# ViT tower on one core: the tokenizer's gate dot products as TensorE matmuls over column groups, with a mask and a sum on VectorE

### What is the reference?

```python
for _ in range(3):
    cur, h, v, d = _dwt2(cur)
    details.append((h, v, d))
aw = sigmoid(cur.reshape(B, -1) @ Wa + ba)
rec = cur * aw[:, :, None]
for (h, v, d), (Wd, bd) in zip(reversed(details), det_params):
    flat = stack([h, v, d], axis=1).reshape(B, -1)
    w = softmax(flat @ Wd + bd, axis=-1)              # 3 gates for each image
    rec = _idwt2(rec, h * w[:, 0], v * w[:, 1], d * w[:, 2])
```

### Which lines change?

The weights of each level stand as they were loaded: for image row i and column j, three outputs side by side. A matmul takes 32 columns' weights (96 of them, three for each column) as the stationary operand and the same 32 columns of all eight images (256) as the moving one, and accumulates all column groups and all bands of a level in one bank. Its result has a product for every pair of a weight's column and an image's column; a mask (`picks`, a new small constant) keeps the pairs of equal columns, a reduction sums them, and a last multiplication spreads the result over the three outputs in `dots`. The matmul with ones behind it is the same. The order of VectorE's and TensorE's work ahead of it is changed as shown.

```diff
+JG = 32
+    picks = np.zeros((3 * JG, JG + 3), f)
+    picks[:, :JG] = np.repeat(np.eye(JG), 3, axis=0)
+    picks[:, JG:] = np.tile(np.eye(3), (JG, 1))
...
+                sp.dma_start(picks[:, :], dram["c_picks"]).then_inc(s["tok_w_in"], 16)
...
@@ VectorE
                 dve.wait_ge(s["lo_done"], 4)
+                nc.vector.tensor_tensor(d1[:, :, 0, :], ...)
                 nc.vector.tensor_tensor(a1[:, :, :], ...)
-                nc.vector.tensor_tensor(d1[:, :, 0, :], ...)
-                nc.vector.tensor_tensor(d1[:, :, 1, :], ...)
-                nc.vector.tensor_tensor(d1[:, :, 2, :], ...)
                 dve.wait_ge(s["a1_done"], 1)
                 nc.vector.tensor_tensor(lh2[:, 0, :, :], ...)
                 nc.vector.tensor_tensor(lh2[:, 1, :, :], ...)
+                nc.vector.tensor_tensor(d1[:, :, 1, :], ...)
+                nc.vector.tensor_tensor(d1[:, :, 2, :], ...)
-                for b in range(B):
-                    for k in range(3):
-                        nc.vector.tensor_tensor_reduce(products(), d1[:, b, :, :], w3v[:, :, :, k], 1.0, 0.0, ALU.mult,
-                                                       ALU.add, dots[:, 3 * b + k:3 * b + k + 1]).then_inc(s["dots_done"], 1)
                 dve.wait_ge(s["c2_done"], 2)
                 nc.vector.tensor_tensor(lh3[:, 0, :, :], ...)
                 nc.vector.tensor_tensor(lh3[:, 1, :, :], ...)
-                (the same loops for c2 with w2v, c3 with w1v, and c3 with wa)
+                def own_columns(to, pairs, pick):
+                    nc.vector.tensor_tensor(to, pairs.rearrange("p (b j) -> p b j", b=B), rep(pick, 1, B), ALU.mult).then_inc(s["own_done"], 1)
+                for level, pairs in enumerate((bank[2], kvbank[:, 0, :], kvbank[:, 1, :])):
+                    dve.wait_ge(s["pairs_ps"], level + 1)
+                    own_columns(own[:, level, :, :], pairs[0:3 * JG, 0:B * JG], picks[:, 0:JG])
+                dve.wait_ge(s["pairs_ps"], 4)
+                own_columns(owna[:, :, :], bank[0][0:JG, 0:B * JG], ident[0:JG, 0:JG])
+                dve.wait_ge(s["own_done"], 4)
+                nc.vector.tensor_reduce(sums[:, :, :], own[:, :, :, :], AX.X, ALU.add).then_inc(s["sums_done"], 1)
+                nc.vector.tensor_reduce(dots[0:JG, 72:80], owna[:, :, :], AX.X, ALU.add).then_inc(s["dots_done"], 1)
+                dve.wait_ge(s["sums_done"], 1)
+                nc.vector.tensor_tensor(dots[0:3 * JG, 0:72].rearrange("p (n k) -> p n k", k=3), rep(sums..., 2, 3),
+                                        rep(picks[:, JG:JG + 3], 1, 3 * B), ALU.mult).then_inc(s["dots_done"], 1)
@@ TensorE
+                def pair_columns(to, w, x, start, stop):
+                    return nc.tensor.matmul(to[0:w.shape[-1], 0:B * JG], w, x, start=start, stop=stop)
+                def level3(k):
+                    pe.wait_ge(s["d1_done"], k + 1)
+                    for j in range(0, P, JG):
+                        ins = pair_columns(bank[2], wd3[:, k, 3 * j:3 * j + 3 * JG], d1[:, :, k, j:j + JG], k == 0 and j == 0, k == 2 and j + JG == P)
+                    return ins
+                pe.wait_ge(s["tok_w_in"], 16 * 13)
+                level3(0)
                 for g in range(2):
                     pe.wait_ge(s["lh2_done"], g + 1)
                     nc.tensor.matmul(kvbank[:, g, :], mat("haar2"), lh2[:, g, :, :], ...)
+                level3(1)
                 pe.wait_ge(s["lh3_done"], 2)
                 nc.tensor.matmul(bank[0][0:64, :], mat("haar3", 64), lh3[:, :, :, :], ...)
-                pe.wait_ge(s["dots_done"], 24 + 24 + 32)
+                level3(2).then_inc(s["pairs_ps"], 1)
+                pe.wait_ge(s["tok_zero"], 3)
+                pe.wait_ge(s["c2_done"], 2)
+                (4 pair_columns of wd2 with c2, 2 of wd1 with c3 behind c3_done, 1 of wa with c3; each level adds 1 to pairs_ps)
+                pe.wait_ge(s["dots_done"], 2)
                 nc.tensor.matmul(bank[1][:, 0:80], ones, dots[:, :], start=True, stop=True).then_inc(s["dots_ps"], 1)
```

More of the change, by code:

```diff
@@ L131, in _shape_constants @@
     far = np.full((1, H1), MASKED, f)
-    return {"c_mats": m, "c_rope_q": rope_q, "c_rope_k": rope_k, "c_buckets": hot, "c_masked": far}
+    picks = np.zeros((3 * JG, JG + 3), f)
+    picks[:, :JG] = np.repeat(np.eye(JG), 3, axis=0)
+    picks[:, JG:] = np.tile(np.eye(3), (JG, 1))
+    return {"c_picks": picks, "c_mats": m, "c_rope_q": rope_q, "c_rope_k": rope_k, "c_buckets": hot, "c_masked": far}
 def rep(ap, axis, n):
@@ L274, in vit_tower_kernel @@
         c3 = sb("c3", [64, 2, B, 32], scope=tok)
-        junk = sb("junk", [P, 2, 3, P], scope=tok)
+        picks = sb("picks", [3 * JG, JG + 3], scope=tok)
+        own = sb("own", [3 * JG, 3, B, JG], scope=tok)
+        owna = sb("owna", [JG, B, JG], scope=tok)
+        sums = sb("sums", [3 * JG, 3, B], scope=tok)
         dots = sb("dots", [P, 80], scope=tok)
@@ L282, in vit_tower_kernel @@
         f3 = sb("f3", [64, 2, B], scope=tok)
-        names = ("tok_w_in tok_zero lo_done a1_done d1_done lh2_done c2_ps c2_done lh3_done c3_ps c3_done dots_done "
+        names = ("tok_w_in tok_zero lo_done a1_done d1_done lh2_done c2_ps c2_done lh3_done c3_ps c3_done pairs_ps own_done sums_done dots_done "
                  "dots_ps logit_done exp_done w_step w_done scaled c3_scaled c2_scaled un3_ps un3_done a2_done un2_ps un2_done a1_new "
@@ L367, in _ @@
                 dve.wait_ge(s["lo_done"], 4)
+                nc.vector.tensor_tensor(d1[:, :, 0, :], lohi[:, :, 0, 0, :], lohi[:, :, 0, 1, :], ALU.subtract).then_inc(s["d1_done"], 1)
                 nc.vector.tensor_tensor(a1[:, :, :], lohi[:, :, 0, 0, :], lohi[:, :, 0, 1, :], ALU.add).then_inc(s["a1_done"], 1)
-                nc.vector.tensor_tensor(d1[:, :, 0, :], lohi[:, :, 0, 0, :], lohi[:, :, 0, 1, :], ALU.subtract).then_inc(s["d1_done"], 1)
-                nc.vector.tensor_tensor(d1[:, :, 1, :], lohi[:, :, 1, 0, :], lohi[:, :, 1, 1, :], ALU.add).then_inc(s["d1_done"], 1)
-                nc.vector.tensor_tensor(d1[:, :, 2, :], lohi[:, :, 1, 0, :], lohi[:, :, 1, 1, :], ALU.subtract).then_inc(s["d1_done"], 1)
                 dve.wait_ge(s["a1_done"], 1)
@@ L374, in _ @@
                 nc.vector.tensor_tensor(lh2[:, 1, :, :], a1[:, :, 0::2], a1[:, :, 1::2], ALU.subtract).then_inc(s["lh2_done"], 1)
[L376 to L389, removed]
-                for b in range(B):
-                    for k in range(3):
-                        nc.vector.tensor_tensor_reduce(products(), d1[:, b, :, :], w3v[:, :, :, k], 1.0, 0.0, ALU.mult,
-                                                       ALU.add, dots[:, 3 * b + k:3 * b + k + 1]).then_inc(s["dots_done"], 1)
+                nc.vector.tensor_tensor(d1[:, :, 1, :], lohi[:, :, 1, 0, :], lohi[:, :, 1, 1, :], ALU.add).then_inc(s["d1_done"], 1)
+                nc.vector.tensor_tensor(d1[:, :, 2, :], lohi[:, :, 1, 0, :], lohi[:, :, 1, 1, :], ALU.subtract).then_inc(s["d1_done"], 1)
                 dve.wait_ge(s["c2_done"], 2)
@@ L396, in _ @@
                 nc.vector.tensor_tensor(lh3[:, 1, :, :], c2[0:64, 0, :, 0::2], c2[0:64, 0, :, 1::2], ALU.subtract).then_inc(s["lh3_done"], 1)
[L397 to L401, removed]
                 dve.wait_ge(l0_in, l0_all)
@@ L405, in _ @@
                 nc.vector.bn_aggr(mvc[:, :], statc[:, :]).then_inc(c["aggr"], 1)
[L406 to L413, removed]
+                dve.wait_ge(s["tok_w_in"], 16 * 13)
+                dve.wait_ge(s["tok_zero"], 3)
+                def own_columns(to, pairs, pick):
[9 more added lines that the diff above has]
+                dve.wait_ge(s["sums_done"], 1)
+                nc.vector.tensor_tensor(dots[0:3 * JG, 0:72].rearrange("p (n k) -> p n k", k=3), rep(sums[:, :, :].rearrange("p l b -> p (l b)"), 2, 3),
+                                        rep(picks[:, JG:JG + 3], 1, 3 * B), ALU.mult).then_inc(s["dots_done"], 1)
                 dve.wait_ge(c["rstd"], 1)
@@ L484, in _ @@
                     nc.tensor.matmul(kvbank[:, g, :], mat("haar2"), lh2[:, g, :, :], start=True, stop=True).then_inc(s["c2_ps"], 1)
+                level3(1)
                 pe.wait_ge(s["lh3_done"], 2)
                 nc.tensor.matmul(bank[0][0:64, :], mat("haar3", 64), lh3[:, :, :, :], start=True, stop=True).then_inc(s["c3_ps"], 1)
-                pe.wait_ge(s["dots_done"], 24 + 24 + 32)
+                level3(2).then_inc(s["pairs_ps"], 1)
+                pe.wait_ge(s["tok_zero"], 3)
+                pe.wait_ge(s["c2_done"], 2)
+                for g in range(2):
+                    for j in range(0, 64, JG):
+                        ins = pair_columns(kvbank[:, 0, :], wd2[:, g, 3 * j:3 * j + 3 * JG], c2[:, g, :, j:j + JG], g == 0 and j == 0, g == 1 and j > 0)
+                ins.then_inc(s["pairs_ps"], 1)
+                pe.wait_ge(s["c3_done"], 1)
+                for g in range(2):
+                    ins = pair_columns(kvbank[:, 1, :], wd1[:, g, :], c3[:, g, :, :], g == 0, g == 1)
```

(3 more changed lines are left out.)

### What does the profiler show before the change?

One profiled execution on the slowest core, in us unless ns is written; L12 is line 12 of the kernel. 1 busy time (PEld: TensorE's weight loads), 2 busy tenths in 40 slices (PEclk: granted clock), 3 DMA queues, 4 the chain that ended last, 5 costly groups with the idle time before them and its releaser, 6 DMA issues. The chain is left out here.

```text
span 824.8 us, 11714 instructions
## 1 busy us (share of the span) xinstructions
PE 639.1 (77%) x3738; PEld 513.0 (62%) x3738; DVE 504.2 (61%) x1454; ACT 286.9 (35%) x664; POOL 217.5 (26%) x191
## 2 busy tenths in 40 slices
PE   0253699899774029999994485999999977999997
PEld 0021466667444029999994364778777856888786
DVE  4977455655414005554464487677667774799796
ACT  0000011111122015555452143455555553465563
POOL 1023334434312704446553732000001030000000
PEclk9655699988865559999998699899999998799999
DMA  8003800000000275654442200000000000000001
GB/s 298 11 0 142 273 1 2 0 0 0 0 1 1 99 228 139 188 154 137 138 155 94 77 27 2 1 2 0 0 0 0 0 2 1 1 0 27 14 14 51
DMA packets 34061, 46.98 MB, mean 57 GB/s; under 512 B 4066, under 2 KB 27316, under 8 KB 33896
## 3 DMA queue, kind: packets, MB, share of 16 engines
q1 hardware_dynamic: 32424, 42.31, 16.0%
q0 software_dynamic: 1600, 4.21, 1.6%
HBM read 34.89 MB, written 9.50 MB: 54 GB/s over the span
## 5 line engine op out<-in xcount | busy, mean ns | idle before, releaser
L1680 ACT ACTIVATE prob<-sx,low 128x129 f32<-128x129 f32 (+1 forms) x128 | 56.8, 446 | 49.9 <-DVE low L1508 49.9
L2143 PE MATMUL bank<-w,yt 128*128 128x256 f32 x256 | 60.3, 380 | 0.9 <-DVE yt L2010 0.7
L1508 DVE CUSTOM_DVE_ANT_0 sx<-bank,toeplitz 128x129 f32<-128x129 f32 (+1 forms) x128 | 38.3, 355 | 27.1 <-issue 19.0
L227 PE MATMUL bank<-w2h,htl 128*108 128x256 f32 x192 | 54.3, 283 | 0.0
L229 PE MATMUL bank<-w2h,hth 128*108 128x256 f32 x192 | 53.8, 280 | 0.0
L228 PE MATMUL bank<-w2l,hth 128*108 128x256 f32 x192 | 53.8, 280 | 0.0
L2143 PEld LDWEIGHTS bank<-w,yt 128*128 128x128 f32 x256 | 47.7, 189 | 9.2 <-DVE yt L2010 2.3
L222 POOL TENSOR_TENSOR w1l<-w,w1h 128x2048 fp32r<-128x2048 f32 x7 | 32.5, 4640 | 77.1 <-ACT w1h L219 77.1
L1202 ACT ACTIVATE hraw<-kvbank,b1t 128x324 f32<-128x324 f32 x64 | 33.9, 532 | 51.8 <-PE kvbank L229 47.0
L227 PE MATMUL kvbank<-xeh,w1l 128*128 128x324 f32 x128 | 43.1, 336 | 5.3 <-POOL w1l L222 2.7
L219 DVE CAST hth<-hraw 128x324 fp32r<-128x324 f32 x64 | 34.0, 540 | 14.3 <-ACT hraw L1202 13.5
(11 more groups left out here) (403 smaller groups left out, 1890.0 us busy)
## 6 DMA issues: line engine op xcount, KB each, us to landing
w<-in_L_ffn_W SPq DMA_DIRECT2D x16, 1024.0 KB, 7.9
xe<-expert_in SPq DMA_DIRECT2D x8, 324.0 KB
expert_in<-zrow SPq DMA_DIRECT2D x10, 256.0 KB
xrow<-in_x SPq DMA_DIRECT2D x2, 1024.0 KB, 7.6
xrow<-hrow SPq DMA_DIRECT2D x4, 512.0 KB
w<-in_L_ffn_w SPq DMA_DIRECT2D x2, 1024.0 KB, 8.6
out<-xrow SPq DMA_DIRECT2D x8, 256.0 KB
expert_out<-ys SPq DMA_DIRECT2D x8, 216.0 KB
```

The source lines that it names most:

```text
L227: nc.tensor.matmul(to, wl, xh, start=start, stop=False)
L1508: ins = nc.vector.tensor_tensor_reduce(sx[i][:, at:at + n], bank[1 + i][:, at:at + n], toeplitz[:, h, at:at + n], -0.125, 3e38, ALU.add, A ...
L1680: ins = nc.scalar.activation(prob[:, h, at:at + n], sx[i][:, at:at + n], ACT.Exp, bias=low[:, i, t:t + 1], scale=-1.0, accum_out=total[slo ...
L2143: ins = nc.tensor.matmul(bank[2 + t][:, 0:D], yt[p % 2][:, m, P * t:P * t + P], w2[:, m, :], start=False, stop=(m == KF - 1))
```

### How fast was the old version?

| what | value |
|---|---|
| median of 3 runs | 823.62 us (821.22 to 825.57) |
| profiled execution: its own time, and its span | 826.67 us, 824.8 us |
| granted TensorE clock over the span | 0.874 of full speed |
| stretch 0 to 20 us: PE busy, DVE busy | 0.10 us, 9.49 us |
| stretch 20 to 46.5 us: PE busy, DVE busy, granted clock | 5.27 us, 26.47 us, 0.62 |
| stretch 46.5 to 70 us: PE busy, DVE busy, granted clock | 12.08 us, 17.87 us, 0.57 |
| stretch 100 to 150 us: PE busy, DVE busy, granted clock | 45.73 us, 26.43 us, 0.95 |

### Did it help?

Faster: a run takes 1.6% less time than it did.

The changed kernel takes 810.72 us (median of four runs, 809.74 to 812.80); the kernel before 824.60 us (median of four runs, 821.22 to 826.03). The ratio is 0.9843, with a 95% interval of 0.9816 to 0.9869: about 13.9 us faster. The profiled executions have spans of 824.8 and 809.5 us.

What follows compares the result with a forecast made beforehand. VectorE's passes bound the stage before, TensorE's queue and a VectorE tail after: 16.7 + 3.8 + 3.0 + 9.5 = 33 us, plus 2.0 us, puts the ones matmul near 35 us, 12 us earlier; 811.5 us, range 806 to 818.

Steps and rivals of the forecast that it cites:

- All later work hangs behind that matmul, so the saving reaches the end nearly whole.: From the matmul with ones to the kernel's end: time saved ahead of it should reach the end nearly whole.
- The queue on TensorE as the new limit: Ahead of the matmul with ones: 19 added 256-column matmuls share one queue with three Haar matmuls, then a VectorE tail.
- TensorE's start, by the landing of the last small load: Start of TensorE's queue: the new small load lands near 16.7 us, the first detail band being ready by then.
- first four of the nineteen 256-column matmuls, at the lower clock: Start of TensorE's queue: four matmuls at the lower clock, 0.94 us each, 3.8 us, to about 20.5 us.
- three Haar matmuls: In TensorE's queue after the first four matmuls: 0.85 to 1.2 us each, 3.0 us in the sum.
- the other fifteen, at the higher clock: Rest of TensorE's queue: fifteen 256-column matmuls at 0.63 us each, 9.5 us, once the clock has risen.
- tail on VectorE: Between TensorE's queue and the matmul with ones: last mask, a 768-element reduction, two small passes, 2.0 us.
- The strongest way to the other side: TensorE's queue: moving operand fed at half speed, clock low; ones matmul near 60 us, kernel about 836 us; slower: 0.03.

### Why was the prediction right?

The forecast was 811.5 us, in a range of 806 to 818 us; the kernel takes 810.72 us, against 824.60 before.

**The main cause.** The gain is the departure of VectorE's 80 multiply-and-sum passes from the only chain in that stage. They ran without a gap from 20.28 to 47.11 us, with 1.2 us of other VectorE work among them, and the matmul with ones waited for the last. Now that matmul starts at 31.95 us, 15.16 us earlier, and the span is 15.3 us shorter. With the new order of VectorE's first operations alone and all passes left in place the kernel took 825.03 us (ratio to before 1.0006, 0.9988 to 1.0023). With only the finest level's 24 passes moved to TensorE the matmul with ones came at 36.32 us, 10.79 us earlier, and the kernel took 814.40 us.

**"All later work hangs behind that matmul, so the saving reaches the end nearly whole."** Right: 15.16 us at the matmul with ones, 15.15 us at the block boundary, 15.3 us at the end; and 10.79 us with 10.8 us for the finest level alone. The medians show 13.9 us, within the scatter of the runs. It is no law of this program: when the twelve matmuls of the finest level were run twice, the matmul with ones came 4.82 us later than in the changed kernel and the block boundary 3.48 us later, because matmuls between the two then ran at TensorE's higher clock (one took 1.14 instead of 1.97 us).

**The queue on TensorE as the new limit.** Right: in the trace its nineteen new matmuls and three Haar matmuls follow each other without a gap from 15.95 to 30.0 us. Doubling the twelve matmuls of the finest level moved the matmul with ones from 31.95 to 36.77 us, which TensorE with slack would not show.

**The terms of the sum.** The forecast put the matmul with ones near 35 us, and it came at 31.95:

| term | forecast | measured |
|---|---|---|
| TensorE's start, by the landing of the last small load | 16.7 us | 15.95 us |
| first four of the nineteen 256-column matmuls, at the lower clock | 3.8 us | 3.49 us (15.95 to 19.44) |
| three Haar matmuls | 3.0 us | 3.42 us (2.42 and 1.00) |
| the other fifteen, at the higher clock | 9.5 us | 7.14 us (1.88, 1.80, 2.85, 0.61) |
| tail on VectorE | 2.0 us | 1.95 us |

The mis-sized term is the fifteen others: 0.63 us for each was taken, in the trace of before, from four matmuls (eight records) that took 2.53 us from 82.98 us on. The forecast read them as run at the higher clock, but the clock rose only in their midst, at 84.26 us (the granted clock stands ahead of the last two figures):

```profile
82.98:84.26 1.28, 1.28 (x4) 1.01 (x3) 0.00 (x0) 0.00 (x0) 0.00 (x0) 0.50 1.02 419
84.26:85.34 1.08, 1.08 (x6) 0.95 (x5) 0.00 (x0) 0.00 (x0) 0.00 (x0) 1.00 1.05 371
```

The trace of the changed kernel has 0.475 us for one (six in 2.85 us). A clean row was to be had in the trace of before, in its chain of waits, from the last stage's f32 matmuls with 256 columns (start, us, line, records):

```profile
713.25 1.73 PE bank L2143 x8
```

That is 0.43 us for one; taken from there, the term would have been 6.5 us. The last small load also landed sooner, 6.5 us after its issue instead of 7.5, so that the first matmul waited for its operand and not for the load.

That the forecast time came so near is in part luck: the gain at the matmul with ones was put 3 us too small (12 instead of 15.16), but the medians show 1.4 us less than the two spans, and the forecast set out from 823.62 us, 1 us below the 824.60 us that is the median of four runs of the kernel before.

**The strongest way to the other side** that the forecast named was that the moving operand, eight pieces of 32 columns far apart, would be fed at half speed and the kernel take about 836 us. It did not happen: at the lower clock the first four took 0.87 us each, where the forecast had 0.94 for full speed; at the high clock two such matmuls, 512 columns together, took 0.90 to 0.95 us, and one Haar matmul with 512 columns took 0.86 us (two in 1.72 us with the finest level's matmuls doubled); half speed would have been twice that. The loads of the 96-column weights are not seen either: eight took 1.54 us beside matmuls of 1.97 us. The Trainium skill, "TensorE: Matmul & The Clock Gate", Part 2, says that the next tile's weights load while the matmul ahead runs; the trace agrees: four matmuls with these eight loads followed each other without a gap in 1.97 us.

### What carries over to other kernels?

When many small passes of one engine are the whole chain of a stage, a form with wasteful arithmetic can still win: here TensorE computes products for all 32 x 32 column pairs and 31 of 32 are thrown away, and 14.0 us of matmuls (Haar included) and 1.95 us of mask and sum replace a stretch of 26.8 us of passes, starting 4.3 us sooner. Check two places, the engine that takes the work over (idle, or with its own queue?) and the tail that puts the result into shape. For the pace of a matmul take a long unbroken run at a known clock from the chain of waits or the timeline, not the mean duration of one record, which holds latency too (a record of the new matmuls lasts 0.38 us, and the next starts 0.22 us after it), nor a run in which the clock changes.

### What did the runs show of the hardware that had not been expected?

TensorE's clock rises at a moment that no count of matmuls fixes. Three kernels here start the same matmuls within 0.15 us of each other (15.95 us in the changed kernel, 15.81 us with the finest level's matmuls doubled, 15.81 us with only the finest level on TensorE). By the starts of the single records, the pace doubled near 20.8 us in the first (Haar records 0.85, 0.71 and 0.43 us apart), near 20.4 us in the second (finest-level records 0.43, 0.33 and 0.22 us apart) and near 21.8 us in the third (Haar records 0.86, 0.85, 0.85 and 0.43 us apart). From the earliest to the latest that is 1.4 us at half pace, 0.7 us of time. In the third, three of the first four Haar records ran at the lower pace:

```profile
15.81 3.70 PE L496 MATMUL bank<-d,wd 128*96 128x256 f32 x8 [15.81 <-DVE d L379]
...
19.30 3.15 PE L508 MATMUL kvbank<-lh,mats 128*128 128x512 f32 x4
...
22.29 1.89 PE L496 MATMUL bank<-d,wd 128*96 128x256 f32 x8
```

The Trainium skill, "TensorE: Matmul & The Clock Gate", Part 1, says that the number of slow matmuls at the start differs from run to run of one kernel; here it differs between kernels with nearly the same start, which fits; two executions of one kernel are not compared here.

The granted clock that the profile gives is not to be trusted at the very start of these traces. For 15.95 to 19.44 us of the changed kernel it reads 1.00, where four matmuls took 0.87 us each; from 21.86 us on the same shape took 0.47 us. The durations decide: the first four ran at the lower level.

```profile
15.95:19.44 3.49, 3.49 (x8) 2.40 (x9) 3.46 (x5) 0.00 (x0) 0.00 (x0) 1.00 1.08 382
```
